# New orders in three rounds and a first batch, first products and stripped logits in a decoder layer's last stage

## The chip, the cores and the metric

One core of a Trainium2 chip runs the kernel. The metric is device microseconds of one execution. Before: 387.41 us, median of 3 runs. Five engines matter: TensorE (PE; its weight loads are the rows PEld), VectorE (DVE), ScalarE (ACT), GpSimd (POOL) and SyncE (SP, which only issues DMAs). Each works its own instructions in order and waits on semaphores.

## The reference, cut

x and ctx are (4, 512, 256) float32. Per batch of 512 tokens:

```
q, k, v = x Wq, x Wk, x Wv                 # 16 heads of 16
A = tril((q k^T / 4)^2)                    # squared scores, causal
x = layernorm(x + (A v / (A 1 + eps)) Wo)
s = softmax(causal(x WQ (ctx WK)^T / 16))
x = layernorm(x + s (ctx WV))
```

Then over all 2048 tokens a mixture of 8 experts, one expert per token:

```
logits = (x w_red) normalised(wg)^T        # 8 per token
e, score = argmax, max of softmax(logits)
h = gelu(x W1[e] + b1[e])                  # 256 -> 512
x = layernorm(x + score * (h W2[e] + b2[e]))
```

The squared scores with a running state in the reference are computed here over the whole causal block.

## The kernel before, in words

Weights and activations that need more than one float32r pass are held as hi (rounded) and lo (the rest) halves; a product of two such is three matmuls. The rest are plain float32 matmuls.

**First batch.** Projections of batch 0, the product WQ WK^T (weights_T, weights_product), the gate weights (gate_T, gate_product) and the first attention, written out once. **Rounds** 0 to 2 (a loop): round i finishes batch i (output projection, norm, cross attention, norm, gate logits, routing) and does the first attention of batch i+1 between those steps. **Last stage**: the same finish for batch 3 with nothing to put between (keep_clock issues idle products of the identity), then the experts: tokens sorted by expert lie in 23 tiles of 128 rows in x2_rows. EARLY = 5 tiles hold only tokens of the first three batches and are fetched ahead of the last routing; tile 5 and later need the scatter of the last batch (sorted_rows) to have landed.

PSUM: three banks (g) go round for all projections and transposes: job n needs the bank of job n-3 emptied (g_slot, g_empty). Four banks (s) hold one unit of squared scores: scores(u) on PE fills all four, square(u) on ACT empties them (L516), and scores(u+1) may start only after that (s_free). POOL masks the unit's diagonal (L382), attend(hg) on PE multiplies by v in four strips of 32 output rows (L755), DVE copies the result out (L1166), heads_T transposes it (L764), DVE divides.

Other lines: transposed L643, keep_clock L651, half_transposed L658 (rows_T, keys), product L666 (all projections), scores L738, cross_scores L785, probs_T L799, cross_out (P·V) L810, logits L823, rank L832 to 836, list_by L845, tile_T L850, up L867 and L872, hidden_T L878, down L890 and L893. On DVE: halved L1118 and L1119, normalised L1195 (rows), columns L1201, low_halves L1249 (lo of W2), tile_T's lo L1255, logits L1266 to 1271, gates L1277 to 1280, slots L1290 to 1304. On POOL: power (1/sqrt) L393, low_half (lo of W1) L431, sorted_rows' scatter L445.

The routing chain of a batch: logits (PE), first maximum as one-hot (DVE), rank of each token in its expert (PE), slot_i (DVE slots), scatter of 4 x 128 rows (POOL). gates is the softmax's denominator and the token numbers; it writes what the scatter carries. In the rounds this runs beside the next attention; in the last stage it is on the way to tile 5.

DVE's order is written out by hand, as PE's is; a helper that waits holds all behind it. In the first batch that order has context_v(0), heads_T(0,1), context_v(1), attend(0,2)'s copy, heads_T(0,2), then the halves of two experts' W1 (four instructions of 1024 columns), then attend(0,3)'s copy. SP's queue issues in order too: after the first loads it waits for the first ctx transposes, then for the bias split, then stores the bias halves and fills x2_rows.

```
def s_free():
    if not (isinstance(s.step, int) and s.value(s.at) == 0):
        pe.wait_ge(s_taken, s.value(s.at))
def step(i, c, known, ahead=(), left=SORTED):     # PE, one expert tile
    if left > 2:
        hidden_T(i, c)
    if left > 3:
        tile_T(i, c + 3)
    if left > 2:
        up(i, c + 2, known, ahead)
    if 1 < left <= 3:
        hidden_T(i, c + 1)
    down(i, c, known)
```

## Time and profile before

| what | value |
|---|---|
| median of 3 runs (range) | 387.41 us (387.04 to 392.06) |
| profiled execution: its own time, its span | 386.31 us, 384.5 us |
| mean granted TensorE clock, share of full | 0.972 |
| busy: PE, DVE, ACT, POOL | 347.6 (90%), 254.8 (66%), 145.5 (38%), 128.4 (33%) us |
| first batch, three rounds, last stage begin at | 0, 60.1, 120.25, 181.0, 240.7 us |
| first step of the regular expert tiles (tile 5 on PE) | 296.93 us |

Times in rows are us from the span's start. Ends of matmuls are modelled, so a busy PE is not PE at its peak; the gaps between its starts are what tells a wait. The clock of TensorE has two levels, 1.2 and 2.4 GHz; 1.00 under PEclk is the higher.

### The profile page before, as it was taken

The numbers are of one execution on the slowest core, as the hardware profiler recorded it, in microseconds if no ns is written. First come the engines' busy times: TensorE is split into PE (matmuls) and PEld (weight loads), VectorE is DVE, ScalarE is ACT, GpSimd is POOL, SyncE is SP. The second block draws the span as 40 slices with busy tenths as digits, with TensorE's granted clock in tenths as the row PEclk, the third lists the DMA queues.
The fourth block names the chain that finished last, engine by engine and source line by source line (L and its number), as shares of the span: only waits on it lengthen the run. The fifth ranks groups of instructions, "written<-read, shape, count | busy, mean of one in ns | idle before, by whom it ended". The sixth has DMA issues, their size and how long they took to land.

```text
span 384.5 us, 8129 instructions
## 1 busy us (share of the span) xinstructions
PE 347.6 (90%) x2657; PEld 262.0 (68%) x2658; DVE 254.8 (66%) x737; ACT 145.5 (38%) x177; POOL 128.4 (33%) x185
## 2 busy tenths in 40 slices
PE   6979979999998999998999998978788999999980
PEld 5755636766566776576686575856667998999970
DVE  3584357697648778548679556888775567676781
ACT  2225532323554235455134445343033333333320
POOL 2063340212228411326420334701023343434353
PEclk9989999999999999999999999999769999999995
DMA  8969001110002201000120000932002122222100
GB/s 253 370 251 338 19 3 55 56 55 3 2 3 68 96 0 55 0 0 0 55 55 0 0 0 9 346 139 57 17 2 86 55 70 68 65 69 63 31 23 0
DMA packets 22936, 27.21 MB, mean 71 GB/s; under 512 B 1952, under 2 KB 19771, under 8 KB 22916
## 3 DMA queue, kind: packets, MB, share of 16 engines
q1 hardware_dynamic: 20996, 22.60, 18.6%
q0 software_dynamic: 1920, 4.35, 3.2%
q8 instruction: 12, 0.20, 0.2%
q14 instruction: 8, 0.07, 0.1%
HBM read 19.64 MB, written 8.22 MB: 72 GB/s over the span
## 4 chain that ended last, share of the span: by engine, by line
PE 65%; DVE 19%; issue 7%; POOL 3%; ACT 2%; DMA 2%; DVEq 0%; SPq 0%; POOLq 0%; ACTq 0%
PE bank L666 15%; PE s_banks L738 10%; PE bank L755 8%; PE s_banks L867 7%; PE bank L890 7%; PE bank L810 3%; PE bank L823 2%; PE bank L764 2%; DVE mx L1224 2%; PE bank L878 2%; DVE s_banks L1223 1%; PE s_banks L872 1%; PE s_banks L850 1%; PE bank L658 1%; PE bank L643 1%
## 5 line engine op out<-in xcount | busy, mean ns | idle before, releaser
L516 ACT ACTIVATE at_space<-s_banks 128x2048 f32<-128x2048 f32 x40 | 75.2, 1879 | 92.4 <-PE s_banks L738 92.4
L382 POOL TENSOR_SCALAR_AFFINE_SELECT at_space<-at_space 128x512 f32<-128x512 f32 (+1 forms) x56 | 39.9, 727 | 115.8 <-ACT at_space L516 115.8
L738 PE MATMUL s_banks<-work 32*128 32x128 f32 (+3 forms) x512 | 45.8, 460 | 0.6 <-ACT at_space L516 0.6
L755 PE MATMUL bank<-at_space,work 128*32 128x128 f32 (+3 forms) x512 | 38.0, 436 | 2.3 <-POOL at_space L382 2.3
L479 POOL DMA_INDIRECT out<-tok,put x23 | 23.6, 1025 | 46.3 <-DVE tok L1542 45.4
L738 PEld LDWEIGHTS s_banks<-work 32*128 32x128 f32 x512 | 22.4, 183 | 14.9 <-ACT at_space L516 5.6
L755 PEld LDWEIGHTS bank<-at_space,work 128*32 128x32 f32 x512 | 14.4, 109 | 26.0 <-issue 19.2
L393 POOL TENSOR_TENSOR rstd<-ve,half 128x2 f32<-128x2 f32 x16 | 12.9, 804 | 45.8 <-DVE ve L1188 45.7
L584 ACT ACTIVATE tok<-s_banks 128x512 f32<-128x512 f32 x23 | 13.7, 598 | 32.5 <-PE s_banks L872 32.5
L1166 DVE COPY batch_space<-bank 128x512 f32<-128x512 f32 x16 | 11.0, 688 | 20.4 <-PE bank L755 20.4
L445 POOL DMA_INDIRECT x_rows<-xr,slot_i x16 | 16.9, 1059 | 17.7 <-DVE slot_i L1304 13.5
L867 PE MATMUL s_banks<-w_hi,w_xqk_hi 128*128 x46 | 21.1, 459 | 1.2 <-DVE w_xqk_lo L1255 1.2
L810 PE MATMUL bank<-tok,batch_space 128*128 128x256 f32 x80 | 19.1, 385 | 2.4 <-DVE batch_space L1231 2.4
L810 PEld LDWEIGHTS bank<-tok,batch_space 128*128 128x128 f32 x80 | 14.6, 190 | 8.0 <-DVE batch_space L1231 6.1
L785 PE MATMUL s_banks<-batch_space 128*128 128x128 f32 (+3 forms) x64 | 18.5, 437 | 1.2 <-DVE batch_space L1201 1.2
L867 PE MATMUL s_banks<-w_lo,w_xqk_hi 128*128 x46 | 18.9, 411 | 0.0
L867 PE MATMUL s_banks<-w_hi,w_xqk_lo 128*128 x46 | 18.8, 409 | 0.0
L536 ACT ACTIVATE batch_space<-s_banks,neg 128x128 f32<-128x128 f32 (+3 forms) x16 | 8.4, 526 | 24.4 <-DVE neg L1225 24.4
L651 PE MATMUL bank<-ident 128*128 128x128 f32 x106 | 15.7, 302 | 1.6 <-POOL ident L356 1.6
L666 PE MATMUL bank<-batch_space 128*128 128x256 f32 x64 | 14.9, 385 | 1.2 <-DVE batch_space L1114 1.2
L1524 DVE TENSOR_TENSOR w_k_lo<-bank,w_k_hi 128x512 fp32r<-128x512 f32 x12 | 8.3, 690 | 11.0 <-ACT w_k_hi L589 11.0
L651 PEld LDWEIGHTS bank<-ident 128*128 128x128 f32 x106 | 14.6, 216 | 1.4 <-POOL ident L356 1.2
(241 smaller groups left out, 848.1 us busy)
## 6 DMA issues: line engine op xcount, KB each, us to landing
work<-in_x SPq DMA_DIRECT2D x8, 512.0 KB, 3.6
w_lo<-in_L_ffn_W SPq DMA_DIRECT2D x1, 4096.0 KB, 16.8
at_space<-in_L_ffn_W SPq DMA_DIRECT2D x4, 1024.0 KB, 10.9
at_space<-x_rows SPq DMA_DIRECT2D x23, 129.0 KB, 2.0
x_rows<-xr SPq DMA_DIRECT2D x1, 2838.0 KB, 11.9
work<-in_ctx SPq DMA_DIRECT2D x4, 512.0 KB, 3.7
out<-tok,put POOLq DMA_INDIRECT x23, 2.5
at_space<-in_L_attn_Wq SPq DMA_DIRECT2D x1, 256.0 KB, 3.0
```

The source lines that it names most:

```text
L382: ins = nc.gpsimd.affine_select(out=diag, in_=diag, compare_op=ALU.is_ge, fill=zero, base=0, pattern=[[0, diag.shape[1]], [1, P]], channel ...
L445: nc.gpsimd.indirect_dma_start(out=x2_rows, out_offset=bass.IndirectOffsetOnAxis(ap=slot_i[:, t:t + 1].bitcast(U32), axis=0), in_=xr[:, t, ...
L479: nc.gpsimd.indirect_dma_start(out=out_rows, out_offset=bass.IndirectOffsetOnAxis(ap=put[:, buf:buf + 1].bitcast(U32), axis=0), in_=res[bu ...
L516: nc.scalar.activation(at[:, unit % 5 * STRIPS:(unit % 5 + 1) * STRIPS, :], s_space[:], ACT.Square, scale=float(F) ** -0.5).then_inc(s_tak ...
L651: nc.tensor.matmul(av_bank[:, 0:P], ident[:], ident[:], start=True, stop=True)
L666: last = nc.tensor.matmul(dst, stationary, moving, start=(n == 0), stop=(n == len(pairs) - 1))
L738: last = nc.tensor.matmul(s_bank[a][:, col:col + L - j * P], k_all[rows, chunk, j * P:(j + 1) * P], q_of[parity][rows, chunk, j * P:L], st ...
L755: last = nc.tensor.matmul(av_bank[32 * a:32 * a + 32, j * P:L], v_ext[:, j, head_of(hg, a), :], at[:, unit * STRIPS + a, col:col + L - j * ...
L785: last = nc.tensor.matmul(bank[:, 0:(q + 1) * P], qpT[:, k, q * P:(q + 1) * P], yT[:, k, 0:(q + 1) * P], start=(k == 0), stop=(k == CK - 1))
L810: last = nc.tensor.matmul(bank[:, q % 2 * C:(q % 2 + 1) * C], probT[:, at_col:at_col + P], xv[:, j, :], start=(j == 0), stop=(j == q))
L867: nc.tensor.matmul(banks[2 + c % 2][:], half_x[:, k, :], half_w[:, bass.ds(e, 1), k, :].rearrange("p a h -> p (a h)"), start=first, stop=F ...
L890: nc.tensor.matmul(banks[6 + c % 2][:, 0:C], half_h[:, k, :], half_w[:, bass.ds(e, 1), k, :].rearrange("p a c -> p (a c)"), start=first, s ...
```

## The change

Four groups of edits. (1) ScalarE runs one tiny Copy as soon as it can. The first batch issues weights_T, weights_product and scores earlier, to_rows(xv,[2,3]) later; DVE takes weights_T's copies before the gate's norm, the xv halves before the context halves, and the bias split after the first copied(qpT). (2) In the rounds the second q product goes behind the second o_n transpose, the hi halves of the transposed context are made by ScalarE (context_high) and DVE makes the lo alone, and gates goes ahead of slots on DVE and ahead of the last square on ScalarE. (3) logits: w_gate, filled up with zeros to 32 columns, is the stationary operand and yT the moving one; the four tiles' logits lie in four strips of 32 rows of a bank. DVE copies them out (gate_copy), one transpose (logits_T) brings tokens back to rows. (4) Last stage: up is split, its products for tiles 0 and 1 are issued before the second rows_T and before logits; low halves, tiles and routing on DVE have a new order; up(4), hidden_T(3) and down(2) go ahead of tile 5.

The diff, semaphores and unchanged lines left out:

```diff
-    X_JOB, Q_JOB, WO_JOB, CTX_JOB, SETUP_CTX = 0, 2 + CK, 8, 15, 10
+    X_JOB, Q_JOB, WO_JOB, CTX_JOB, SETUP_CTX = 0, 2 + CK, 8, 15, 11
...
-        w_gate = sb("w_gate", [P, CK, E])
+        w_gate = sb("w_gate", [P, CK, P // TT])
...
+
+            def context_high(i):
+
+                for m in range(CK):
+                    act.wait_ge(g_full, i * G_PER + G_FIRST + CTX_JOB + m + 1)
+                    nc.scalar.activation(ctxT[0][:, m, :], g_bank[(G_FIRST + CTX_JOB + m) % G_BANKS][:], ACT.Copy).then_inc(ctx_rounded, 1)
...
+            nc.scalar.activation(copied_once[:], of_parity[:, 0:1], ACT.Copy)
             high_halves(0, 0, 0, CK)
...
-                high_halves(i + 1, i * G_PER + G_FIRST, X_JOB, Q_JOB)
+                high_halves(i + 1, i * G_PER + G_FIRST, X_JOB, Q_JOB, between=1)
                 square(i + 1, 0)
                 square(i + 1, 1)
+                context_high(i)
                 softmax(i)
-                for unit in range(2, UNITS):
+                for unit in range(2, UNITS - 1):
                     square(i + 1, unit)
                 gates(i)
+                square(i + 1, UNITS - 1)
                 for n in range(2):
                     high_half(i, n)
...
             tile_T(0, 0)
             tile_T(0, 1)
+            tile_T(0, 2)
             gates(ROUNDS)
             gelu(0, 0)
             gelu(0, 1)
-            tile_T(0, 2)
...
+            hidden_T(0, 0)
+            tile_T(0, 3)
+            gelu(0, 2)
+            hidden_T(0, 1)
+            tile_T(0, 4)
+            gelu(0, 3)
+            hidden_T(0, 2)
+            gelu(0, 4)
+            hidden_T(0, 3)
+            tile_T(0, EARLY)
+            tile_T(0, EARLY + 1)
+            gelu(0, EARLY)
...
             def logits(last_chunk):
                 wait_emptied(last_chunk)
                 bank, job = g_slot()
-                for t in range(TT):
-                    for k in range(CK):
-                        last = nc.tensor.matmul(bank[:, t * E:(t + 1) * E], yT[:, k, t * P:(t + 1) * P], w_gate[:, k, :],
+                for k in range(CK):
+                    for t in range(TT):
+                        last = nc.tensor.matmul(bank[32 * t:32 * t + 32, 0:P], w_gate[:, k, :], yT[:, k, t * P:(t + 1) * P],
                                                 start=(k == 0), stop=(k == CK - 1))
-                last.then_inc(g_full, 1)
+                last.then_inc(gate_rows, 1)
                 return bank
+
+            def logits_T(b, bank):
+
+                pe.wait_ge(gate_copied, b + 1)
+                nc.tensor.transpose(bank[:, P:2 * P], gates_T, ident[:]).then_inc(g_full, 1)
...
+            def up_products(i, c, known):
...
+
+            def up(i, c, known, ahead=(), products=True):
+
+                if products:
+                    up_products(i, c, known)
                 for tile in ahead:
                     expert(i, tile, known)
-                nc.tensor.matmul(banks[2 + c % 2][:], ones_r, b1_halves[:, bass.ds(e * HID, HID)],
+                nc.tensor.matmul(banks[2 + c % 2][:], ones_r, b1_halves[:, bass.ds(known[c] * HID, HID)],
                                  start=False, stop=True).then_inc(h_full, 1)
...
             to_rows(w_in["v"], xT, [2, 3])
             weights_done = weights_T()
             scores(1)
+            wait_emptied(weights_done)
+            weights_product()
+            scores(2)
             context_done = context_T(0)
-            wait_emptied(weights_done)
-            xqk_done = weights_product()
             gate_done = gate_T()
-            scores(2)
+            pe.wait_ge(w_ready, 5)
+            scores(3)
             wait_emptied(gate_done)
             gate_done = gate_product()
             wait_emptied(context_done)
-            wait_emptied(xqk_done)
             to_columns(w_in["xqk"], ctxT, [0])
             wait_emptied(gate_done)
-            pe.wait_ge(w_ready, 5)
-            scores(3)
+            scores(4)
             attend(0, 0)
-            scores(4)
+            scores(5)
             to_columns(w_in["xqk"], ctxT, [1])
             heads_T(0, 0)
-            scores(5)
+            scores(6)
             attend(0, 1)
-            scores(6)
+            scores(7)
             to_rows(w_in["xv"], ctxT, [0, 1])
             heads_T(0, 1)
-            scores(7)
-            to_rows(w_in["xv"], ctxT, [2, 3])
             scores(8)
             attend(0, 2)
             scores(9)
+            to_rows(w_in["xv"], ctxT, [2, 3])
             heads_T(0, 2)
             attend(0, 3)
             assert g.at == G_FIRST
...
                 sums_done = heads_T(i, GROUPS - 1)
                 transposed(o_n, [0])
                 wait_emptied(x_done)
-                to_columns(w_in["q"], xT)
+                to_columns(w_in["q"], xT, [0])
                 wait_emptied(sums_done)
                 o_done = transposed(o_n, [1])
+                to_columns(w_in["q"], xT, [1])
                 k_done = to_columns(w_in["k"], xT, [0])
                 wait_emptied(o_done)
                 to_rows(w_o, yT)
...
                 heads_T(i + 1, 1)
                 bank = logits(rows_done)
                 scores(8)
+                logits_T(i, bank)
                 attend(i + 1, 2)
                 scores(9)
                 rank(i, bank)
...
             keep_clock(5)
             cross_out(1, done)
             rows_T(ROUNDS, 0)
-            keep_clock(4)
             s_free()
             tile_T(0, 0)
+            tile_T(0, 1)
             keep_clock(6)
+            pe.wait_ge(w1_halved, E)
+            pe.wait_ge(ordered, 1)
+            known = {}
+            up_products(0, 0, known)
             rows_done = rows_T(ROUNDS, 1)
-            tile_T(0, 1)
-            keep_clock(2)
+            up_products(0, 1, known)
             bank = logits(rows_done)
-            pe.wait_ge(w1_halved, E)
             pe.wait_ge(ones_ready, 1)
-            pe.wait_ge(ordered, 1)
             pe.wait_ge(b1_back, 16)
-            known = {}
-            up(0, 0, known, (1,))
+            up(0, 0, known, (2,), products=False)
+            up(0, 1, known, (3,), products=False)
+            logits_T(ROUNDS, bank)
+            tile_T(0, 2)
             rank(ROUNDS, bank)
-            up(0, 1, known, (2,))
-            tile_T(0, 2)
             pe.wait_ge(g_empty, g.value(g.at))
             hidden_T(0, 0)
             tile_T(0, 3)
-            up(0, 2, known, (3,))
+            up(0, 2, known, (4,))
+            hidden_T(0, 1)
+            pe.wait_ge(experts_known, 1)
+            list_by(av_bank, 0, page_e[:, 0:1]).then_inc(listed, 1)
             pe.wait_ge(b2_back, 16)
             pe.wait_ge(w2_halved, E)
             down(0, 0, known)
-            pe.wait_ge(experts_known, 1)
-            list_by(av_bank, 0, page_e[:, 0:1]).then_inc(listed, 1)
-            hidden_T(0, 1)
             tile_T(0, 4)
-            up(0, 3, known, (4,))
+            up(0, 3, known)
+            hidden_T(0, 2)
             pe.wait_ge(routed, 1)
             down(0, 1, known)
+            up(0, 4, known, (5,))
+            hidden_T(0, 3)
+            down(0, 2, known)
+            tile_T(0, EARLY)
+            down(0, 3, known)
+            tile_T(0, EARLY + 1)
+            up(0, EARLY, known, (6,))
...
-                pe.reg_mov(register, known[2 + n])
-            full = (SORTED - 5) // XG
-            assert 2 + full * XG + 2 < SORTED
+                pe.reg_mov(register, known[4 + n])
+            full = (SORTED - 7) // XG
+            assert 4 + full * XG + 2 < SORTED
             with pe.Fori(0, full) as i:
-                known = {2 + n: pe.snap(register, min_val=0, max_val=E - 1) for n, register in enumerate(next_experts)}
-                for u in range(2, 2 + XG):
+                known = {4 + n: pe.snap(register, min_val=0, max_val=E - 1) for n, register in enumerate(next_experts)}
+                for u in range(4, 4 + XG):
                     step(i, u, known, (u + 3,))
                 for n, register in enumerate(next_experts):
-                    pe.reg_mov(register, known[2 + XG + n])
-            left = 2 + full * XG
+                    pe.reg_mov(register, known[4 + XG + n])
+            left = 4 + full * XG
             known = {left + n: pe.snap(register, min_val=0, max_val=E - 1) for n, register in enumerate(next_experts)}
             for t in range(left, SORTED):
                 step(0, t, known, [t + 3] if t + 3 < SORTED else [], SORTED - t)
...
+            def context_low(i, m):
+
+                dve.wait_ge(ctx_rounded, i * CK + m + 1)
+                bank = g_next()
+                nc.vector.tensor_tensor(ctxT[1][:, m, :], bank[:], ctxT[0][:, m, :].bitcast(F32), ALU.subtract).then_inc(g_empty, 1)
+
...
             def gate_product():
                 bank = g_next()
-                nc.vector.tensor_copy(w_gate[:].rearrange("p k e -> p (k e)"), bank[:, 0:CK * E]).then_inc(g_empty, 1)
+                nc.vector.tensor_copy(w_gate[:, :, 0:E], bank[:, 0:CK * E].rearrange("p (k e) -> p k e", e=E)).then_inc(g_empty, 1)
...
+            def gate_copy(b):
+
+                dve.wait_ge(gate_rows, b + 1)
+                nc.vector.tensor_copy(gates_T, g_bank[g.at % G_BANKS][:, 0:P]).then_inc(gate_copied, 1)
+
             def logits(b):
                 bank = g_next()
-                lg = bank[:, 0:TT * E].rearrange("p (t e) -> p t e", e=E)
+                lg = bank[:, P:2 * P].rearrange("p (t e) -> p t e", t=TT)[:, :, 0:E]
                 wide = [P, TT, E]
...
+            own(nc.vector.memset(w_gate[:], 0.0))
...
             values()
-            dve.wait_ge(bias_loaded, 32)
-            own(nc.vector.tensor_copy(bias_hi.bitcast(F32R), bias_raw))
-            nc.vector.tensor_tensor(bias_raw.bitcast(F32R), bias_raw, bias_hi, ALU.subtract).then_inc(bias_split, 2)
+            weights_T()
             dve.wait_ge(gate_loaded, 32)
...
-            weights_T()
-            halved_columns(CK)
             weights_product()
-            gate_T()
             dve.wait_ge(xv_loaded, 16)
             halved([w[:] for w in w_in["xv"]], xv_raw).then_inc(w_ready, 1)
+            halved_columns(CK)
+            gate_T()
             gate_product()
             copied(qpT, [0])
+            dve.wait_ge(bias_loaded, 32)
+            own(nc.vector.tensor_copy(bias_hi.bitcast(F32R), bias_raw))
+            nc.vector.tensor_tensor(bias_raw.bitcast(F32R), bias_raw, bias_hi, ALU.subtract).then_inc(bias_split, 2)
             attend(0, 0)
             copied(qpT, [1])
             heads_T(0)
...
                 heads_T(GROUPS - 1)
                 copied(yT, [0])
                 odd_heads(i + 1, 0)
+                copied(yT, [1])
                 odd_heads(i + 1, 1)
-                copied(yT, [1])
                 copied(k_all, [0])
                 dve.wait_ge(res_loaded, i * 16 + 16)
                 attn_out(0)
...
                 columns(0)
                 columns(1)
                 s.at += 2
-                halved_columns(1)
+                context_low(i, 0)
                 cross_scores(range(2))
-                halved_columns(2, 1)
+                context_low(i, 1)
                 cross_scores(range(2, TT))
                 probs_T(0)
                 copied(qpT, [0])
...
                 columns(1)
                 context_v(0)
                 heads_T(1)
+                gate_copy(i)
                 logits(i)
                 attend(i + 1, 2)
+                gates(i)
                 slots(i)
                 context_v(1)
                 heads_T(2)
-                gates(i)
                 attend(i + 1, 3)
...
             first_lists()
             probs_T(1)
             variance(0)
-            low_halves([2])
+            low_halves([2, 3])
             dve.wait_ge(rows_stored, ROUNDS * (16 * TT) + 16)
             rows(ROUNDS, 0)
-            low_halves([3])
             cross_out(1)
+            tile_T(0, 0)
+            tile_T(0, 1)
+            rows(ROUNDS, 1)
             columns(0)
-            low_halves([4])
-            rows(ROUNDS, 1)
-            tile_T(0, 0)
             columns(1)
-            tile_T(0, 1)
-            low_halves([5])
+            low_halves([4, 5])
+            gate_copy(ROUNDS)
             logits(ROUNDS)
-            low_halves([6])
+            tile_T(0, 2)
             gates(ROUNDS)
             slots(ROUNDS)
+            low_halves([6])
             bookkeeping(more=False)
...
             low_halves([7])
-            tile_T(0, 2)
-            step(0, 0)
+            hidden_T(0, 0)
+            tile_T(0, 3)
+            hidden_T(0, 1)
             last_list()
-            for c in range(1, 4):
-                step(0, c)
+            tile_T(0, 4)
+            residual(0, 0)
+            hidden_T(0, 2)
+            finish(0, 0)
+            residual(0, 1)
+            hidden_T(0, 3)
+            tile_T(0, EARLY)
+            finish(0, 1)
+            residual(0, 2)
+            tile_T(0, EARLY + 1)
             first_tail = tail.at
             full = (SORTED - 7) // XG
             with dve.Fori(0, full) as i:
```

## Rows read from the trace of the kernel before

**Rows 1.** Busy time by stage (start:end, length, busy (count) per engine, PEclk, DMA, GB/s)

```profile
25.20:28.60 3.40, 3.40 (x12) 1.88 (x11) 2.69 (x5) 0.00 (x0) 2.89 (x19) 0.50 0.22 62
...
120.25:181.00 60.75, 58.61 (x484) 40.27 (x484) 42.44 (x126) 25.74 (x25) 22.00 (x28) 1.00 0.11 35
...
274.40:284.60 10.20, 10.20 (x42) 8.79 (x41) 6.70 (x27) 2.49 (x4) 0.00 (x0) 0.50 0.00 2
```

**Rows 2.** TensorE in order of time (start, length), second round and the last boundary

```profile
120.25 0.65 PE L764 MATMUL bank<-ident,batch_space 128*128 128x128 f32 x4 [1.03 <-DVE batch_space L1166]
...
126.80 3.71 PE L666 MATMUL bank<-batch_space 128*128 128x256 f32 x16 [0.39 <-DVE batch_space L1114]
...
146.05 1.53 PE L810 MATMUL bank<-tok,batch_space 128*128 128x256 f32 x6 [0.67 <-DVE batch_space L1231]
...
240.70 0.66 PE L764 MATMUL bank<-ident,batch_space 128*128 128x128 f32 x4 [1.39 <-DVE batch_space L1166]
```

**Rows 3.** VectorE in order of time, end of the second round

```profile
179.71 0.68 DVE L1166 COPY batch_space<-bank 128x512 f32<-128x512 f32 x1
```

**Rows 4.** One line's instructions (durations in ns: least/median/most)

```profile
L1280 DVE COPY xr<-token_of x4: 173/1193/1197, 118.3 to 281.9; 128x4 int32<-128x4 int32 x4
```

**Rows 5.** TensorE and ScalarE in order of time, around the logits

```profile
167.30 1.88 ACT L516 ACTIVATE at_space<-s_banks 128x2048 f32<-128x2048 f32 x1 [1.65 <-PE s_banks L738]
167.65 1.85 PE L823 MATMUL bank<-w_gate,batch_space 128*128 128x8 f32 x16
169.43 1.14 PE L738 MATMUL s_banks<-work 32*128 32x512 f32 x8
```

**Rows 6.** Instructions of line 755 alone, one attend: PE, PEld

```profile
156.31:158.67 2.36, 2.36 (x32) 0.89 (x32) 1.00 0.00 0
```

**Rows 7.** Groups by line (busy us, mean ns of one, idle before)

```profile
L755 PEld LDWEIGHTS bank<-at_space,work 128*32 128x32 f32 x512 | 14.4, 109 | 26.0 <-issue 19.2 <-POOL at_space L382 5.8
...
L1249 DVE TENSOR_TENSOR at_space<-at_space,work 128x1024 fp32r<-128x1024 f32 x8 | 9.7, 1216 | 0.0
...
L526 ACT ACT_TABLE_LOAD x1 | 1.3, 1283 | 6.0 <-PE bank L643 6.0
```

**Rows 8.** TensorE in order of time, first batch

```profile
9.26 0.73 PE L666 MATMUL bank<-x_halves,w_q_hi 128*128 128x512 f32 x2 [2.02 <-DVE x_halves L1134]
...
23.83 0.66 PE L643 MATMUL bank<-ident,work 128*128 128x128 f32 x4 [1.99 <-DVE at_space L1114]
...
56.96 1.07 PE L755 MATMUL bank<-at_space,work 128*32 128x384 f32 x16 [2.32 <-POOL at_space L382]
```

**Rows 9.** VectorE in order of time, first context half

```profile
24.30 0.67 DVE L1118 CAST x_halves<-bank 128x512 fp32r<-128x512 f32 x1
```

**Rows 10.** TensorE in order of time, last stage

```profile
273.93 0.75 PE L658 MATMUL bank<-ident,xr 128*128 128x128 f32 x4 [2.72 <-DVE xr L1195]
...
275.76 3.42 PE L823 MATMUL bank<-w_gate,batch_space 128*128 128x8 f32 x16
...
296.93 0.44 PE L850 MATMUL s_banks<-ident,at_space 128*128 128x128 f32 x2 [1.59 <-DMA at_space<-x_rows]
```

**Rows 11.** VectorE in order of time, last stage

```profile
273.15 0.73 DVE L1195 TENSOR_SCALAR xr<-tok,mv,rstd 128x256 f32<-128x256 f32 x2
...
284.81 0.17 DVE L1304 CAST slot_i<-gsum 128x4 int32<-128x4 f32 x1
```

**Rows 12.** GpSimd in order of time, last scatter

```profile
285.77 2.04 POOL L445 DMA_INDIRECT x_rows<-xr,slot_i  x1 [13.50 <-DVE slot_i L1304]
288.12 0.97 POOL L445 DMA_INDIRECT x_rows<-xr,slot_i  x1 [0.30 <-issue]
```

**Rows 13.** The chain that ended last, in order of time: up products, 16 tiles apart

```profile
301.23 1.39 PE s_banks L867 x6
...
362.56 1.39 PE s_banks L867 x6
```

**Rows 14.** DMA issues (KB each, median us to landing)

```profile
x_rows<-xr SPq DMA_DIRECT2D x1, 2838.0 KB, 11.9
```

38 lines of the change are left out of this document (20 added, 18 removed).

## The prediction

> **What bounds the kernel now.** I read the busy time by stage first. A round is 60.75 us, TensorE works for 58.61 of them at full clock, and the next engine for 42.44 [rows 1]. So a round can only shorten where TensorE waits or does less. Next I read TensorE's own rows for the few gaps that its idle notes show. In a round these are 1.03 us at the boundary (1.39 at the last one), 0.39 before the output projection and 0.67 before the first half of P·V, all waits for VectorE [rows 2]. Then the first batch: 2.02 us before the q product, 1.99 before the second context transpose, 2.32 inside the last attention product [rows 8]. Last, the stage after the rounds: 2.72 us before the last row transposes, then the logits at 3.42 us against 1.85 in a round because the clock reads 0.50, and 1.59 us for tile 5 [rows 1, 5, 10]. After that the 18 remaining tiles run at one per 3.83 us ((362.56 - 301.23)/16) with TensorE never idle [rows 13]; the change reorders nothing in that period.
>
> **The rounds, part by part.** Each is costed on the second round.
>
> Output projection: to_rows(w_o) waits 0.39 us for VectorE's copy of the second o_n chunk [rows 2]. The second q product (about 1.4 us) now stands between that transpose and the projection, and the copy moves ahead of the second odd_heads. The wait is covered: -0.39. If VectorE were 1.4 us late there, it would be back.
>
> Context halves: VectorE made hi and lo from PSUM, four instructions of 0.67 to 0.69 us [rows 9], two of them in front of cross scores 0 and two between 1 and 2. ScalarE takes the two hi copies; it is idle between square(1) and the softmax, so they cost nothing as long as the context transposes end before the first maximum. VectorE's last maximum comes some 0.75 us earlier (it is then held by TensorE's scores), more than the 0.67 us that P·V waits [rows 2]: -0.67.
>
> Logits: 16 instructions of 8 columns, 1.85 us [rows 5], each with a full weight load, become 16 of 128 columns in four strips of 32 rows. The nearest row is attend, which runs four strips at a time: 32 instructions over 1280 columns per strip in 2.36 us [rows 6]. 256 columns give 2.36 x 256/1280 = 0.47, say 0.5 us; with no overlap between strips it would be four times that, 1.9. I take 0.5, as attend has the same form. But the logits were also cover. scores(8) may not start before square(7) has emptied the four score banks: 1.88 us from 167.30, so to 169.18, and scores(8) started at 169.43 [rows 5]. Less logits time only brings it to 169.2, and TensorE stands still for 0.8 us: -0.25. The added transpose, behind scores(8), costs 0.15: net -0.1 rather than the -1.35 of the instruction count. VectorE's added copy (about 0.3 us) lies beside scores(8). Behind the transpose wait attend(2) and scores(9), and then rank, which has about 1.9 us in hand.
>
> The Trainium skill, "TensorE: Matmul & The Clock Gate", Part 3, says that a weight load overlaps running matmuls only when its row group differs. Strips of 32 output rows share the row group, so by it each of the 16 loads (109 ns, [rows 7]) would add to the 0.5 us: 2.2 us. The trace speaks against it: attend's 32 loads add up to 3.5 us inside 2.36 us of matmuls [rows 6, 7].
>
> Round boundary: the last VectorE work of a round was gates(i), whose int32 copy takes 1.19 us (0.17 when alone, [rows 4]) while GpSimd makes the low halves; attend's copy waits behind it until 179.71 [rows 3] though TensorE's products had ended some 1.3 us before. With gates ahead of slots that copy starts at once and the 1.03 us go. What is late next is the chain of the new x: transposes, ScalarE's hi, VectorE's two lo's, q. From scores(8) I count 11.65 us to q against 12.23: -0.6 for each of two boundaries. The third opens the last stage, which has no x: -1.15 of its 1.39 [rows 2]. The exponential now stands before square(9) on ScalarE: 0.22 us, hidden by attend(2).
>
> Rounds: 3 x (0.39 + 0.67 + 0.1) + 2 x 0.6 + 1.15 = 5.8 us.
>
> **First batch.** copied_once loads ScalarE's table at the start: its 1.28 us [rows 7] stood inside the 2.02 us before q [rows 8]; -1.3. weights_T right behind values() removes the 1.99 us stall [rows 8] and the half clock that followed it (0.50 from 25.2 to 28.6, [rows 1]). In exchange gate_product now waits for gate_T's copies, behind the halved product, the xv halves and four context halves on VectorE (24.30 shows one of the four, [rows 9]): about 1.8 us of new idle. Moving to_rows(xv,[2,3]) behind scores(9) covers the mask that cost 2.32 us [rows 8], but VectorE's order still has context_v(1) ahead of attend's copy, so heads_T(0,2) waits two copies, 1.4 us. Chaining by row I get heads_T(0,2) 1.6 us earlier. What follows is VectorE's w1 halves, then attend's copy; one of the four ran beside a mask and need not. The bias split moves some 13 us back, and SP's queue with it: two bias stores and the 11.9 us fill of x2_rows [rows 14] start near 35 and land near 48, ahead of VectorE's waits for them (before context_v(0) for the stores, near 57 for the fill): nothing. Sum -2.0 with full clock. There are two new idle stretches, 1.8 and 2.3 us long. One of 1.99 us was followed by half clock, one of 2.32 was not [rows 1, 8]: each costs up to 1.7 us, half of some 3.4. I take -1.2, bounds -2.2 and +0.9.
>
> **Last stage** (times as if it began when it did). Two low halves (1.22 us each, [rows 7]) leave the way of cross_out(1) and the second rows(): it comes at 271.75 instead of 273.15 [rows 11], or at 272.4 if GpSimd's power is held up by two low halves in a row. The first products fill the gap: TensorE has 1.4 us of them before the row transposes and 1.4 before the logits, so the 2.72 us idle and the half clock behind it (10.2 us, [rows 1]) should go. From the second rows(): normalise 0.75, transposes and two column copies 1.7, low halves 4 and 5 2.4 (they stand ahead of the gate copy), gate copy and transpose 0.7, logits on VectorE 1.2, tile 2's half 0.4, gates 0.65, slots 2.4: 10.1 us, so slot_i at 281.9 instead of 284.98 [rows 11]. Four scatters follow, the first slow beside a low half (2.04 against 0.97, [rows 12]); now low 6 and 7 both lie there, some 0.5 us more than before. Tile 5, which TensorE began at 296.93 [rows 10], is there near 293.8. TensorE meanwhile: down(0) waits for low 7 and its own lo, 285.7; then three downs, two ups and three transposes, 2.35 tiles of 3.83 us = 9.0, so it reaches tile 5 at 294.7 without a wait, 2.2 us before 296.93. By then up(4), hidden_T(3) and down(2) are done too, 3.6 us more than before. Together 5.8; less up to 0.7 for the power: 5.3. A quiet stretch remains (about 275.8 to 280.2, with 0.8 us of work); half clock behind it falls on up(2), which has 1.5 us to spare.
>
> **Sum.** 1.2 + 5.8 + 5.3 = 12.3 us, from the profiled execution's 386.31 (span 384.5): 374.0. The median of the runs, 387.41, lies 1.1 above it: 375.1.
>
> **Rivals.** (a) The clock falls again in the last stage: the quiet stretch from 275.8 and the wait before down(0) both bring half clock onto the nine us that lead to tile 5, and a fall each into the first batch. For it: the 2.72 us gap was followed by it, and logits at half clock cost 1.6 us [rows 5, 10]. Against: the new gaps are mostly shorter. Last stage 1.7, first batch 0: 386.31 - 7.5 + 1.1 = 379.9. (b) The rounds give little: VectorE is as late as before at P·V or the boundary, since its in-order queue only moves. It decides if the cross scores chain gains under 0.1 us. Rounds 2 instead of 5.8: 378.9. (c) The strips' weight loads do not overlap: 0.5 + 16 x 0.109 [rows 7] is 2.2 us of logits, so scores(8) comes 0.6 later instead of 0.25 earlier, three times, and the last logits lose 1.7: 379.4. Against: [rows 6]. It is the rule of the Trainium skill's page above. (d) No clock falls anywhere new and the power is not held up: 2.2 + 6.2 + 6 give 373.0, or 371 with full gain of the early tiles. (e) Slower: the clock stays at half from the first products to tile 5. TensorE has about 17 us of work in those 23; at half clock 34, so tile 5 comes 10.8 us later than forecast, the stage loses 5.5 instead of gaining 5.3, and with two falls the first batch loses 0.9: 386.31 + 0.6 + 1.1 = 388.0. It decides where low clock lasts over about 12 us; 10.2 us in one piece has been seen [rows 1].
>
> **Chances.** Forecast 0.50, (a) 0.18, (b) 0.16, (c) 0.03, (d) 0.10, (e) 0.03. About 2%, 7.7 us, is what a measurement here can tell from no change; 379.7 is the line. Forecast, (c), (d), most of (b) and under half of (a) lie below it: 0.82 faster, 0.15 same, 0.03 slower. The range reaches from (d)'s lower end, 370.0, past (a) with the first batch's loss, 381.5.
>
> **What would show it.** Logits at 0.5 us in strips and 0.8 us idle before scores(8). No idle before the projection or before L810's first product in a round. heads_T at a boundary without wait, q with one of about 0.4. A table load near 2 us, q near 8.0. Idle near 26 to 28 before the gate product. slot_i some 3 us earlier relative to the stage's begin, tile 5 without a wait. The forecast is wrong if PEclk shows new halves near 28, 58 or in the last stage, or if VectorE, not TensorE, ends the waits that I took away.

## The result and the profile after

The change is faster: 374.6 us median (373.05 to 375.58, 4 runs) against 388.13 for the kernel before on the same chip (387.04 to 392.06, 4 runs), ratio 0.963, 95% interval 0.955 to 0.971. The profiled execution took 375.45 us, its span is 373.6 (384.5 before).

The length of each stage, read from starts on TensorE: the q products open the first batch and the rounds, the last heads_T opens the last stage, and its end is TensorE's last product.

| kernel | first batch | round 0 | round 1 | round 2 | last stage | ratio to before |
|---|---|---|---|---|---|---|
| before | 51.56 | 60.64 | 60.27 | 58.97 | 133.10 | |
| after | 51.25 | 59.86 | 58.43 | 56.47 | 127.82 | 0.963 |
| difference | -0.31 | -0.78 | -1.84 | -2.50 | -5.28 | |

The first q product adds 0.10 (9.26 to 9.16), and the sum is -10.8, of the 10.9 by which the spans differ. By stage (start:end, length, busy (count) of PE, PEld, DVE, ACT, POOL, then PEclk, DMA share, GB/s), after:

```profile
28.00:33.00 5.00, 4.20 (x18) 2.86 (x22) 1.79 (x6) 1.46 (x1) 3.02 (x5) 0.66 0.31 105
60.40:64.00 3.60, 3.60 (x11) 2.91 (x12) 1.25 (x3) 0.66 (x1) 0.00 (x0) 0.54 0.43 146
119.00:177.45 58.45, 57.02 (x482) 38.50 (x481) 39.88 (x124) 26.95 (x28) 21.54 (x27) 1.00 0.11 36
274.50:279.00 4.50, 3.89 (x13) 3.31 (x14) 4.15 (x19) 1.80 (x4) 1.25 (x1) 0.62 0.01 4
```

Where [rows 1] had one low stretch in the first batch and 10.2 us of it in the last stage, after has two in the first batch and its end, and a short one at 275 to 279. TensorE in order of time, after (start, length, ..., idle before and what ended it): first batch, first boundary, projection, P·V, logits. A row ends with the stretch that was asked for, so its count can be a part of the whole.

```profile
6.49 1.09 PE L669 MATMUL bank<-ident,work 128*128 128x128 f32 x8 [1.14 <-DMA work<-in_x]
...
9.16 0.73 PE L692 MATMUL bank<-x_halves,w_q_hi 128*128 128x512 f32 x2 [0.68 <-DVE x_halves L1179]
...
28.80 0.61 PE L753 MATMUL bank<-at_space 16*128 16x8 f32 x4 [1.28 <-DVE at_space L1209]
...
53.13 0.55 PE L790 MATMUL bank<-ident,batch_space 128*128 128x128 f32 x3 [1.38 <-DVE batch_space L1217]
...
59.19 0.65 PE L790 MATMUL bank<-ident,batch_space 128*128 128x128 f32 x4 [2.09 <-DVE batch_space L1217]
...
118.36 0.65 PE L790 MATMUL bank<-ident,batch_space 128*128 128x128 f32 x4
119.57 0.66 PE L669 MATMUL bank<-ident,tok 128*128 128x128 f32 x4 [0.56 <-DVE x_halves L1179]
...
125.04 1.24 PE L692 MATMUL bank<-batch_space 128*128 128x256 f32 x5
...
143.44 0.89 PE L836 MATMUL bank<-tok,batch_space 128*128 128x256 f32 x3
...
164.57 0.66 PE L790 MATMUL bank<-ident,batch_space 128*128 128x128 f32 x4
165.16 0.64 PE L849 MATMUL bank<-batch_space,w_gate 128*32 128x128 f32 x16
166.64 1.14 PE L764 MATMUL s_banks<-work 32*128 32x512 f32 x8 [0.83 <-ACT at_space L519]
...
167.97 0.64 PE L781 MATMUL bank<-at_space,work 128*32 128x512 f32 x4
```

The waits of [rows 2] ahead of the projection and of P·V have no note any more; the boundary's 1.03 has become 0.56 before the o_n transposes. In place of [rows 8]'s 1.99 stand 1.28 before the gate product, 1.38 before heads_T(0,2) and 2.09 before the last heads_T. For that last one VectorE's copy (L1217) comes behind its W1 halves, though the products it copies had ended near 56.1:

```profile
57.24 1.22 DVE L1164 TENSOR_TENSOR w_lo<-w_lo,w_hi 128x1024 fp32r<-128x1024 f32 x1
58.38 0.68 DVE L1217 COPY batch_space<-bank 128x512 f32<-128x512 f32 x1
```

The last stage, TensorE and then VectorE:

```profile
267.94 0.49 PE L684 MATMUL bank<-ident,xr 128*128 128x128 f32 x3
...
269.93 0.64 PE L849 MATMUL bank<-batch_space,w_gate 128*32 128x128 f32 x16
...
280.61 0.36 PE L925 MATMUL bank<-work,w_k_hi 128*128 x1 [0.83 <-DVE w_k_lo L1582]
...
289.66 0.39 PE L881 MATMUL s_banks<-ident,at_space 128*128 128x128 f32 x2
```

```profile
276.51 0.17 DVE L1360 CAST slot_i<-gsum 128x4 int32<-128x4 f32 x1
...
278.51 1.22 DVE L1300 TENSOR_TENSOR at_space<-at_space,work 128x1024 fp32r<-128x1024 f32 x1
```

The row transposes (267.94) and tile 5 (289.66) start without a wait, against 2.72 and 1.59 us in [rows 10]. slot_i comes 41.3 us after the stage's heads_T, against 44.1 [rows 11].

### The profile page after: what moved, and what is told of

Same layout as the page of the kernel before. It is cut to its first block, busy times and chain, and to the rows that moved or that the text cites. A ratio compares the mean times of both kernels' runs of the same rounds, so it can differ in the third digit from the quotient of the medians.

```text
span 373.6 us, 8102 instructions
## 1 busy us (share of the span) xinstructions
PE 340.9 (91%) x2649; PEld 254.4 (68%) x2650; DVE 247.2 (66%) x736; ACT 149.1 (40%) x184; POOL 126.8 (34%) x185
## 4 chain that ended last, share of the span: by engine, by line
PE 78%; DVE 12%; issue 3%; ACT 2%; DMA 1%; POOL 1%; SPq 0%; DVEq 0%; ACTq 0%; POOLq 0%
PE bank L692 20%; PE s_banks L764 11%; PE bank L781 10%; PE s_banks L897 8%; PE bank L925 8%; PE s_banks L811 4%; PE bank L836 4%; PE bank L669 3%; PE bank L913 2%; PE bank L684 2%; PE bank L790 2%; ACT at_space L519 2%; PE s_banks L907 1%; DMA work<-in_x 1%; DVE at_space L1300 1%
## 5 line engine op out<-in xcount | busy, mean ns | idle before, releaser
L385 POOL TENSOR_SCALAR_AFFINE_SELECT at_space<-at_space 128x512 f32<-128x512 f32 (+1 forms) x56 | 38.5, 703 | 112.0 <-ACT at_space L519 112.0
L1217 DVE COPY batch_space<-bank 128x512 f32<-128x512 f32 x16 | 11.0, 690 | 14.3 <-PE bank L781 14.3
L1582 DVE TENSOR_TENSOR w_k_lo<-bank,w_k_hi 128x512 fp32r<-128x512 f32 x12 | 8.3, 690 | 10.8 <-ACT w_k_hi L601 10.8
L607 ACT ACTIVATE w_xqk_hi<-s_banks 128x256 fp32r<-128x256 f32 x23 | 8.6, 379 | 17.0 <-PE s_banks L881 17.0
L677 PE MATMUL bank<-ident 128*128 128x128 f32 x94 | 13.9, 302 | 1.6 <-POOL ident L359 1.6
L913 PE MATMUL bank<-ident,tok 128*128 128x128 f32 x92 | 14.1, 277 | 1.2 <-DVE gtmp L1350 1.2
```

Of the source, the lines that this page charges most:

```text
L385: ins = nc.gpsimd.affine_select(out=diag, in_=diag, compare_op=ALU.is_ge, fill=zero, base=0, pattern=[[0, diag.shape[1]], [1, P]], channel ...
L913: last = nc.tensor.transpose(banks[4 + c % 2][:, k * P:(k + 1) * P], act_h[c % 2][:, k * P:(k + 1) * P], ident[:])
```

## The experiments

Every kernel ran beside the kernel before, three rounds each, in three groups (before: 386.97, 387.57, 387.33 us). Their intervals are 0.6 to 0.8% wide to either side, 2.4 to 3.1 us, more than most single parts. So parts are read from stage lengths, which in stages at full clock repeat to 0.1 us from kernel to kernel. Unless said otherwise a kernel is the changed one with one edit.

| kernel | median us | ratio (95%) | first batch | round 0 | round 1 | round 2 | last stage |
|---|---|---|---|---|---|---|---|
| after | 374.6 | 0.963 (0.955 to 0.971) | 51.25 | 59.86 | 58.43 | 56.47 | 127.82 |
| last_old | 380.04 | 0.982 (0.974 to 0.990) | 51.27 | 59.90 | 58.45 | 56.48 | 133.35 |
| first_old | 372.79 | 0.963 (0.955 to 0.970) | 51.05 | 58.65 | 58.45 | 56.48 | 127.90 |
| fill_first | 373.99 | 0.963 (0.956 to 0.970) | 51.80 | 58.45 | 58.45 | 56.48 | 127.57 |
| w1_early | 368.87 | 0.951 (0.944 to 0.957) | 46.64 | 58.41 | 58.45 | 56.47 | 127.89 |
| logits_old | 374.49 | 0.966 (0.959 to 0.973) | 51.28 | 59.77 | 58.37 | 56.39 | 127.80 |
| ctx_dve | 377.62 | 0.972 (0.966 to 0.979) | 52.85 | 59.57 | 59.16 | 57.21 | 127.88 |
| gates_late | 375.03 | 0.967 (0.961 to 0.973) | 49.71 | 60.32 | 58.93 | 57.64 | 127.18 |
| q_together | 375.73 | 0.967 (0.961 to 0.974) | 51.30 | 60.67 | 59.11 | 57.17 | 127.90 |
| no_first | 377.05 | 0.972 (0.966 to 0.978) | 51.31 | 59.89 | 58.42 | 56.47 | 131.87 |
| w1_xv | 370.17 | 0.957 (0.951 to 0.963) | 48.22 | 58.34 | 58.42 | 56.41 | 127.81 |
| w1_xv_pool | 371.24 | 0.960 (0.954 to 0.967) | 46.65 | 58.37 | 58.40 | 56.41 | 130.56 |
| w1_xv_pool_fill | 373.1 | 0.964 (0.958 to 0.971) | 46.64 | 58.41 | 58.42 | 56.44 | 130.78 |

**last_old.** The last stage in the order of before, on three engines (strips kept):

```
-tile_T(0, 1); keep_clock(6); up_products(0, 0, known); rows_T(ROUNDS, 1); up_products(0, 1, known)   # PE
+keep_clock(6); rows_T(ROUNDS, 1); tile_T(0, 1); keep_clock(2)
-low_halves([2, 3]) ... low_halves([4, 5]); gate_copy(ROUNDS)                                        # DVE
+low_halves([2]) ... low_halves([3]) ... low_halves([4]) ... low_halves([5]); gate_copy(ROUNDS)
```

> The last stage goes back to the order of the kernel before on TensorE, VectorE and ScalarE (the logits stay in strips); first batch and rounds stay as changed. The prediction's last term says that this order is worth 5.3 us: 374.6 + 5.3 = 379.9, with the 2.7 us wait before the last row transposes and half clock behind it back in the trace, and tile 5 about 56 us after the stage's first heads_T. Rival: most of the gain of the stage is the strips, which stay, or the earlier begin of the stage: then it costs 2 us or less, 376.6 at most. Second rival: the old order now meets full clock, since the strips shorten what ran at half: 378.

380.04, and the stage is 5.53 us longer; the wait before the row transposes is back:

```profile
267.92 1.12 PE L670 MATMUL bank<-ident,xr 128*128 128x128 f32 x4 [2.73 <-DVE xr L1224]
```

The first theory (379.9) holds against both rivals (376.6, 378): the order, not the strips or an earlier begin, is worth the 5.3.

**first_old.** The first batch in the order of before; the early table load stays.

> The first batch goes back to the order of the kernel before on TensorE and VectorE (the early table load and everything later stay as changed). By the prediction the reorder alone is worth 0.7 us net of clock losses, up to 2.0 without them: 375.3, at most 376.6. By the trace of after it is worth less than nothing: from the q product to the q product of the first round it saves 0.3 us (51.25 against 51.56), but leaves half clock on the 1.4 us that follow: 373.5, with the q product of the first round near 60.7 and the output projection 5.3 us after it instead of 6.2.

372.79; first batch and round 0 together are 109.70 us, against 111.11 in after. The medians cannot tell the two kernels apart. In this execution first_old's clock stayed full at 28 to 33 us and fell once, at 56 to 60.5 (0.63). gates_late (below) has the new order with one fall in about the same place: 49.71 + 60.32, less 0.50 for its own edit, is 109.53. So with the clock alike the two orders of the first batch are worth the same within 0.2 us, read from one execution of each, and after's second fall makes it the longer one.

**fill_first.** Idle products in the two gaps of the first batch.

```
 scores(3)
+keep_clock(9)
...
 attend(0, 3)
+s_free()
+keep_clock(12, s_bank[0])
```

> Nine products of the identity with itself behind scores(3) and twelve behind the last attention product of the first batch, where TensorE stood still for 1.3 and 2.1 us; nothing reads their results. If the two stretches of half clock (29 to 33 and 60.4 to 64) come from these gaps, TensorE keeps its full clock and the two cost 1.7 and 1.4 us less: 374.6 - 3.1 = 371.5, with 1.00 under PEclk in both stretches. If the low clock comes from something else, no change: 374.6; if the products delay what stands behind them, 0.5 us slower.

373.99, half a microsecond better at most, though the clock is 1.00 in both stretches. Round 0 is 58.45 instead of 59.86: the 1.4 us of the second stretch are real. But the first batch grew to 51.80, against 49.71 at full clock in gates_late, for both fills were sized wrongly. Nine products are 18 rows and 2.27 us, in a gap of 1.28, and the gate product came 0.9 us later behind q than in gates_late. The second fill:

```profile
55.84 2.94 PE L676 MATMUL s_banks<-ident 128*128 128x128 f32 x24
58.62 1.04 PE L669 MATMUL bank<-ident,work 128*128 128x128 f32 x8
```

Twelve products are 24 rows and 2.94 us, in a gap of 2.1, and the x transposes behind them came after the time at which VectorE wanted them.

**w1_early.** VectorE makes the last W1 halves where it was idle, and copies attend(0,2) ahead of context_v(1). The run does not part the two.

```
 heads_T(1)
+dve.wait_ge(w1_loaded, 16); for e in range(2 * ROUNDS, E): halved(...w1...)
+attend(0, 2)
 context_v(1)
-attend(0, 2)
 heads_T(2)
-dve.wait_ge(w1_loaded, 16); for e in range(2 * ROUNDS, E): halved(...w1...)
 attend(0, 3)
```

> VectorE makes the halves of the last two experts' W1 right behind the division of heads_T(1), where it was idle from 46.8 to 51.8 us, and copies attend(0,2) ahead of context_v(1). If the end of the first batch hangs on VectorE's queue, as the prediction said (w1 halves in front of the last copy), heads_T(0,2) comes at 51.8 instead of 53.1 us, the last heads_T near 56 instead of 59.2, the q product near 57.4 instead of 60.4, and no gap of 2 us is left that lets the clock fall: 374.6 - 3.0 - 1.4 = 370.2. If the masks of GpSimd or the load of x bound the end just behind VectorE, at most 1 us: 373.6. If the clock falls all the same: 371.6.

368.87, better than expected. TensorE at the two places:

```profile
49.88 0.60 PE L790 MATMUL bank<-ident,batch_space 128*128 128x128 f32 x4
...
53.72 0.65 PE L790 MATMUL bank<-ident,batch_space 128*128 128x128 f32 x4
54.94 0.66 PE L669 MATMUL bank<-ident,tok 128*128 128x128 f32 x4 [0.56 <-DVE x_halves L1179]
55.62 0.47 PE L692 MATMUL bank<-x_halves,w_q_hi 128*128 128x512 f32 x1
```

Both heads_T start without a wait, q at 55.62, and the clock reads 1.00 from 25 to 64 us. From the first q to the first projection it is 51.39 us against 57.44 in after: 6.0 less, of which some 3.0 are the two clock stretches (below) and 3.0 the waits. This is the fastest kernel of the study.

**logits_old.** The logits as 16 products of 8 columns again, no copy, no transpose.

> The logits go back to 16 products of 8 columns with a full weight load each, without copy and transpose, in the rounds and in the last stage; all orders stay as changed. The prediction says that the strips are worth 0.1 us a round, since scores(8) waits for the square in any case; in the last stage the trace of after has VectorE's low halves in front of the copy, so little there: 374.6 + 0.3 to 0.6 = about 375. Rival, the count of instructions: 1.85 - 0.64 = 1.2 us for each of four logits, 379.4.

374.49; every round 0.06 to 0.09 us shorter with the old form, the last stage the same (127.80).

```profile
163.62 0.66 PE L789 MATMUL bank<-ident,batch_space 128*128 128x128 f32 x4
164.11 1.85 PE L848 MATMUL bank<-w_gate,batch_space 128*128 128x8 f32 x16
165.89 1.14 PE L763 MATMUL s_banks<-work 32*128 32x512 f32 x8
166.96 0.64 PE L780 MATMUL bank<-at_space,work 128*32 128x512 f32 x4
```

scores(8) starts behind 1.85 us of logits without a wait. From heads_T to the attention product it is 3.34 us here and 3.40 in after (164.57 to 167.97): 1.2 us of work less, and a wait of 0.83 and the transpose in its place. The rival, the count of instructions, is out.

**ctx_dve, gates_late, q_together.** One edit of the rounds undone in each (VectorE makes the context's hi; gates behind heads_T(2); both q products in one).

> VectorE makes the hi halves of the transposed context again in the rounds, ScalarE none; all else stays as changed. By the prediction 0.67 us of waiting come back before the first product of P*V in each round: 374.6 + 2.0 = 376.6. Rival: VectorE has slack now that gates and the copies are ordered anew, 0.3 us a round at most: 375.5.

> gates goes behind slots and heads_T(2) on VectorE again, all else stays as changed. By the prediction the copy of the last attend waits for the int32 copy beside GpSimd's low halves again: 0.6 us for each of two round boundaries and 1.15 before the last stage, 374.6 + 2.35 = 377.0, with about 1 us before the boundary's heads_T in the trace. Rival: the x chain, which leaves 0.56 us idle before the o_n transposes, hides it: 375.0.

> Both q products stand ahead of the second o_n transpose again on TensorE, and the second copy of o_n behind both odd heads on VectorE. By the prediction 0.39 us of waiting come back before the output projection in each round: 374.6 + 1.2 = 375.8. Rival: the half clock behind the first boundary covers it in round 0, and nothing else changes: 375.4; or VectorE is early enough now: 374.6.

Medians 377.62, 375.03, 375.73. The waits come back at their places, each kernel's own row:

```profile
144.80 0.45 PE L835 MATMUL bank<-tok,batch_space 128*128 128x256 f32 x1 [0.67 <-DVE batch_space L1281]
```

```profile
117.30 0.65 PE L790 MATMUL bank<-ident,batch_space 128*128 128x128 f32 x4 [1.04 <-DVE batch_space L1217]
```

```profile
125.01 0.48 PE L692 MATMUL bank<-batch_space 128*128 128x256 f32 x1 [0.40 <-DVE batch_space L1158]
```

Round 1 grows by 0.73, 0.50 and 0.68, and the three with the logits' -0.06 make 1.85; the change took 1.84 from that round. So the parts add up to the whole within 0.1 us. Round 2 grows by 0.74, 1.17 and 0.70, but of gates_late's 1.17 the last stage gives 0.64 back (127.18): after waits there 0.47 us before the output projection instead, for a reason given below. The low first batch of gates_late (49.71) and the high one of ctx_dve (52.85) are not their edits, which touch the rounds alone, but the clock: 1.00 and 0.72 from 25 to 37 us, 0.86 in after.

**no_first.** The products of tiles 0 and 1 behind the logits, whole, as part of up.

> The products of tiles 0 and 1 stand behind the logits again, whole, where after had only their bias product there; the new orders of the last stage stay. The prediction named these products as what fills the 2.7 us wait before the last row transposes and holds the clock. If they matter for more than filling, the logits now run at half clock (1.3 us instead of 0.64), the transpose of the logits comes behind 2.8 us of products, and slot_i and tile 5 move by 1 to 2 us: 374.6 + 1.5 = 376.1. Rival: they only fill; VectorE's copy of the logits ends at 271.7 in any case, TensorE is late by 0.8 at most, and its wait before the first down product (until VectorE's last low half at 279.7) takes that up: 374.6 to 375.0.

377.05 (375.65 to 378.21), the last stage 4.05 longer in the profile: both numbers above the first theory's 1.5, and the rival is out.

```profile
264.00:268.00 4.00, 1.58 (x16) 1.19 (x18) 3.39 (x11) 0.00 (x0) 0.69 (x1) 0.93 0.08 22
267.90:274.90 7.00, 6.92 (x32) 5.19 (x33) 2.42 (x3) 0.00 (x0) 0.00 (x0) 0.55 0.00 0
```

```profile
275.07 0.19 DVE L1320 TENSOR_REDUCE gmx<-bank 128x4 f32<-128x32 f32 x1 [4.75 <-PE bank L857]
```

TensorE stands still for most of 264 to 268 us, then logits and products run at half clock, and the transpose of the logits stands behind all of them: VectorE waits 4.75 us for it. The first products use a wait, keep the clock and empty the way of the routing chain; this run does not part the three.

**w1_xv.** w1_early, and in the rounds half of the second context projection between the logits and scores(8).

> The kernel with the early W1 halves, and in the rounds one of the two halves of the second context projection (0.85 us of TensorE) moves from behind rank to between the logits and scores(8), where TensorE stands still for 0.84 us. If that idle is pure waiting for the square, each round loses up to 0.84: 368.9 - 2.5 = 366.4. What was behind rank also covers the masks of the last unit: if these bind now, 0.3 to 0.5 us of each come back in front of the last attend: 367.6. If scores(8), 0.1 late, moves the whole chain of squares: 368.9.

370.17 and rounds of 58.34, 58.42, 56.41: at most 0.1 us a round gained over w1_early (the first batch is 1.6 longer than w1_early's by the clock, 0.86 from 25 to 37). scores(8) starts 0.84 us behind the logits as before, now with work between, but the time comes back at the last attention product. ScalarE and then GpSimd of w1_xv:

```profile
100.41 1.88 ACT L519 ACTIVATE at_space<-s_banks 128x2048 f32<-128x2048 f32 x1 [1.64 <-PE s_banks L772]
103.55 1.88 ACT L519 ACTIVATE at_space<-s_banks 128x2048 f32<-128x2048 f32 x1 [1.26 <-PE s_banks L772]
...
107.18 1.88 ACT L519 ACTIVATE at_space<-s_banks 128x2048 f32<-128x2048 f32 x1 [1.64 <-PE s_banks L772]
```

```profile
109.19 1.26 POOL L385 TENSOR_SCALAR_AFFINE_SELECT at_space<-at_space 128x512 f32<-128x512 f32 x2 [3.00 <-ACT at_space L519]
```

Squares start 3.14 and 3.63 us apart, as in after, and the last product waits for the masks behind the third (0.47 us inside it). From scores(8) on the chain of scores, squares and masks sets the end of a round, and filling TensorE's idle time in it brought next to nothing. That fits the strips, which bring nothing either.

**w1_xv_pool, w1_xv_pool_fill.** On top of w1_xv, GpSimd takes two of VectorE's low halves in the last stage, VectorE makes its own later, and the transpose of the logits goes ahead of two bias products; then also seven idle products in the stage's quiet stretch.

```
 power(2 * ROUNDS + 1)
+for e in (E - 2, E - 1): low half of w2 on GpSimd, two operations of 512 columns
...
-low_halves([4, 5])
 gate_copy(ROUNDS)
-low_halves([6]) ... low_halves([7])
+low_halves([4]) ... low_halves([5])
...
-up(0, 0, ...); up(0, 1, ...); logits_T(ROUNDS, bank)     # PE
+logits_T(ROUNDS, bank); up(0, 0, ...); up(0, 1, ...)
```

> On top of that, GpSimd makes the low halves of the last two experts' W2 in the last stage (it is idle from 266.8 to 277.5 us in the trace of after), VectorE copies the logits at once and makes its last two halves behind slots, and the transpose of the logits stands ahead of the two bias products. If VectorE's queue sets the last stage, slot_i and the first down product come 0.9 to 1.3 us earlier: 1.1 below the kernel without it. Rival: GpSimd's and VectorE's operations hold each other up (an int32 copy took 1.19 us beside such halves, 0.17 alone), and the routing loses what the halves gave: the same time, or 0.5 us slower.

> The same, and three idle products of the identity ahead of rank and four behind it in the last stage, in the quiet stretch after which the clock read 0.50 for 4 us in the trace of after; nothing reads them. If the low clock comes from that quiet stretch, the products of tile 2 run at full clock, 1.3 us faster, and the first down product comes up to 1.0 us earlier than without them: 1.0 below. If the first down product waits for VectorE, no difference.

371.24 and 373.1: the last stage is 2.75 and 2.97 longer than in w1_xv. GpSimd, then VectorE of the first:

```profile
259.23 0.69 POOL L396 TENSOR_TENSOR rstd<-ve,half 128x2 f32<-128x2 f32 x1 [3.64 <-DVE ve L1255]
259.88 5.09 POOL L476 TENSOR_TENSOR at_space<-at_space,work 128x512 fp32r<-128x512 f32 x4
```

```profile
259.95 2.64 DVE L1262 TENSOR_SCALAR xr<-tok,mv,rstd 128x256 f32<-128x256 f32 x2
...
268.89 0.42 DVE L1322 TENSOR_TENSOR w_xqk_lo<-s_banks,w_xqk_hi 128x256 fp32r<-128x256 f32 x1 [1.22 <-ACT w_xqk_hi L613]
```

Two normalisations that take 0.41 us each alone take 1.37 and 1.35 beside GpSimd's operations of 1.30, and they are what the row transposes wait for: 1.9 us. Later VectorE waits 1.22 us for ScalarE's half of tile 2 (268.89), whose transposes now stand behind the two bias products; that is the other edit of this run. The rival is right, and the loss is larger than it claimed. With the fill the clock read 1.00 to the end of the stage and nothing was gained: the first down product waited 1.75 us for VectorE instead.

## Why the prediction was right, and where it was wrong

Predicted 375.1 (370.0 to 381.5), measured 374.6. By its terms, in the frame of the profiled executions:

| term | predicted | measured |
|---|---|---|
| first batch | -1.2 (-2.2 to +0.9) | +1.0: -0.4 to the first round's q, +1.4 half clock behind it |
| rounds | -5.8 | -6.5 (round 0 at full clock, 58.45) |
| last stage | -5.3 | -5.3 |
| sum | -12.3 | -10.8 |

**First batch: the term that was mis-sized.** It lies outside its own bounds. The early table load did what was said: of eight profiles with the x transposes between 5.03 and 5.19 us, five have q at 7.70 to 7.86 and three, whose transposes took 1.53 to 1.92 us instead of 1.09, at 8.21 to 8.47, against 9.26 [rows 8]. In after itself x landed 1.24 us later (6.49 against 5.25), which is no part of the change; without that the term is -0.2. The waits came as predicted: "about 1.8 us of new idle" before the gate product was 0.39 + 1.28, heads_T(0,2) waited 1.38 for 1.4, and W1 halves set the end (rows at 57.24 and 58.38; w1_early). At full clock the batch gained 3.2 us and not 2.0: 1.34 from the first x transpose to q (4.01 to 2.67), 1.85 from q to q (51.56, with its one fall, to gates_late's 49.71). What failed is the step "I take -1.2": for the two falls of the clock, "each costs up to 1.7", it set 0.8 us against the sum of -2.0, and both came. The early one costs 1.6 (51.25 to 51.31 in five kernels that had it at 0.86, 49.71 in gates_late without), the late one 1.4 (59.86 against 58.41 to 58.45): 3.0 together, of which the kernel before paid one. So -3.2, 3.0 and x's 1.24 make the +1.0. The order itself, at like clock, gave 0.2 (first_old), since VectorE's W1 halves stood in the way of what heads_T(0,2) won. The sign that the prediction named for being wrong, halves near 28 and 58, did show.

**Rounds.** Projection 0.39: q_together gives 0.68 to 0.70, of which 0.40 is the wait; the rest has no row of its own. P·V 0.67: 0.73. Logits net 0.1: -0.06 to -0.09, for the right reason with 0.64 for "say 0.5" and 0.83 for 0.8 of idle. Boundary 0.6: 0.50. Last boundary 1.15: 1.17 in the round, of which 0.64 is lost again in the last stage (below), so this term was too large by half. Rival (b), VectorE as late as before, is out.

The row at 165.16 also decides rival (c). The Trainium skill, "TensorE: Matmul & The Clock Gate", Part 3, would have each of the strips' weight loads wait for the running products; the 16 loads of 106 to 110 ns, 1.7 us together, lie inside 0.64 us of logits. The page and the measurement differ, and the measurement decides.

**Last stage.** The sum is right, and so are most of its steps: slot_i ends 41.5 us after the stage's begin (forecast 281.9 - 240.7 = 41.2; the durations listed for it add up to 10.2, not 10.1), the first down product starts at 45.4 (45.0), tile 5 at 54.5 (54.0), without a wait. But the term "less up to 0.7 for the power" is right in size for another reason. The power took 1.60 us, as it had before (1.59), and held up nothing: it ended at 262.43, while VectorE was in its own low halves until the normalisation. GpSimd, then VectorE, after:

```profile
260.83 1.60 POOL L396 TENSOR_TENSOR rstd<-ve,half 128x2 f32<-128x2 f32 x1 [14.55 <-DVE ve L1239]
```

```profile
260.66 2.35 DVE L1300 TENSOR_TENSOR at_space<-at_space,work 128x1024 fp32r<-128x1024 f32 x2
262.93 0.73 DVE L1246 TENSOR_SCALAR xr<-tok,mv,rstd 128x256 f32<-128x256 f32 x2
```

What cost as much stands at the stage's begin. There VectorE makes a 128x128 operand (L1528, L1470 before). In after the stage begins while GpSimd still makes the round's low halves, and this operation ends with them. GpSimd and VectorE of after, then VectorE of gates_late:

```profile
235.64 2.49 POOL L434 TENSOR_TENSOR w_lo<-w_lo,w_hi  x2
```

```profile
236.95 1.26 DVE L1528 TENSOR_SCALAR w_q_hi<-ones,two_rows 128x128 fp32r<-128x128 bf16 x1
```

```profile
236.91 0.28 DVE L1528 TENSOR_SCALAR w_q_hi<-ones,two_rows 128x128 fp32r<-128x128 bf16 x1
```

1.26 us instead of 0.28 (0.29 before) make VectorE 0.6 us later, and small operations right behind it add 0.15 (its two low halves start 25.5 us after the begin, against 24.7 before), and gates_late, without it, has a stage 0.64 shorter. So 5.3 came out partly by luck: the prediction gave away about 0.5 us where nothing was lost, and did not see a loss of 0.64.

The low clock of rival (a) did come, at 275 to 279 us, but on up(2), where the prediction said that it has time to spare: the down product behind it waited 0.83 us for VectorE. It ended before 279, so rival (e), low clock up to tile 5, is out; (d), no new fall, is out by the first batch.

So that the total came out within 0.5 us of the median is partly luck: in the profiled pair the first batch is 2.2 us worse than its term and the rounds 0.7 better, and the executions scatter (that pair differs by 10.9 us, the medians taken side by side by 13.5, against the forecast's 12.3).

## What to carry to other kernels

Price an edit at what is late next, not at what it takes off an engine: the strips took 1.2 us of work from TensorE four times and gave nothing, since a chain through another engine set the end. When an order is written out by hand, look for a helper that stands in a queue ahead of what is waited for while its engine was idle earlier; moving the W1 halves, with one copy, was worth 3 us of waits and some 3 of clock, the change's own new order of the first batch 0.2. And when a gap like these is opened, price the clock fall behind it in full: it came more often than not.

## What was not expected of the hardware

**The same gap does not always cost the clock.** The 0.39 and 1.28 us of waiting near 27 us are in eleven kernels; seven of them read 0.72 or 0.86 from 25 to 37 us, four read 1.00. The 2.1 us wait near 57 was followed by a low clock in six of seven. A wait of 1.98 us before the context transposes had half clock behind it in the kernel before, and none in first_old.

**VectorE's plain operations stop for GpSimd's.** 0.41 us became 1.37 beside operations of 1.30. The Trainium skill, "SBUF — State Buffer", section "Who interferes with whom", says that a tensor_scalar in the two-port mode and a GpSimd operation hold the shared ports for a whole instruction and block each other; the rows agree with a wait for a whole operation, while no row shows the mode. The 128x128 operation of the last stage, 0.28 alone and 1.26 beside GpSimd's low halves, is such a case, and so is the int32 copy, 0.17 us in after, where it no longer lies beside those halves, and 1.19 before [rows 4]. It goes the other way too: GpSimd's power took 1.60 us beside VectorE's low halves and 0.69 without them.

**The first load scatters.** The x transposes began between 5.03 and 6.96 us in the 14 profiles, and everything behind moves along: more than several of the parts measured here. In the five latest TensorE waited 0.46 to 1.60 us for x.
